# A graph layer's segment sum moved between the linear part and the gates in TensorE's order, into two PSUM banks in turn

## The edit

TensorE does the segment sum of group g-2 after the linear part of group g and before its gates, where it was last in the step. It writes into the banks `ps_s` and `ps_e` in turn, so that it waits for the sum of the group before the last one to be added up. VectorE adds up and makes `vals_lo` ahead of the features' one-hot (`pick`), where the one-hot was first. The diff, cut to its core:

```diff
-        ps_s = ps_s_bank[:, 0:VCOLS]
         ps_e = ps("ps_e", [P, 512])
+        ps_s = [bank[:, 0:VCOLS] for bank in (ps_s_bank, ps_e)]
...
-            def add_up(g, blk):
+            def add_up(g, s, blk):
...
-                dve.tensor_tensor(row, row, ps_s[:, 0:VROW], ALU.add).then_inc(s_acc, 1)
+                dve.tensor_tensor(row, row, ps_s[s][:, 0:VROW], ALU.add).then_inc(s_acc, 1)
...
                     blk = dve.value_load(blk_row[0:1, bass.ds(g - 3, 1)], min_val=0, max_val=BLOCKS)
+                if not (fixed(g) and g < 3):
+                    add_up(g - 3, 1 - s, blk)
+                if not (fixed(g) and g < 2):
+                    low(g - 2, s)
                 if not (fixed(g) and g + 3 >= GROUPS):
                     compare(g + 3, i + (u + 3) // SLOTS, (u + 3) % SLOTS)
-                if not (fixed(g) and g < 3):
-                    add_up(g - 3, blk)
-                if not (fixed(g) and g < 2):
-                    low(g - 2, s)
...
-            def layer2(g, s, f):
+            def linear(g, f):
...
+            def layer2(g, s):
                 pe.wait_ge(s_hid, g * PAIRS + 1)
...
-                if not (fixed(g) and g < 1):
-                    pe.wait_ge(s_acc, g)
+                if not (fixed(g) and g < 2):
+                    pe.wait_ge(s_acc, g - 1)
                 for t in range(TILES):
-                    pe.matmul(ps_s[:, :], leave[:, s, t, :], vals_hi[:, s, t, :], start=(t == 0), stop=False)
-                    last = pe.matmul(ps_s[:, :], leave[:, s, t, :], vals_lo[:, s, t, :],
+                    pe.matmul(ps_s[s], leave[:, s, t, :], vals_hi[:, s, t, :], start=(t == 0), stop=False)
+                    last = pe.matmul(ps_s[s], leave[:, s, t, :], vals_lo[:, s, t, :],
                                      start=False, stop=(t == TILES - 1))
...
-                layer2(g, u % 2, u % 3)
+                linear(g, u % 3)
                 if not (fixed(g) and g < 2):
                     segment(g - 2, u % 2)
+                layer2(g, u % 2)
```

More of the change, by code:

```diff
@@ L934, in _ @@
             leaky(g, 1)
-            add_up(g - 2, blks[0])
+            add_up(g - 2, 1, blks[0])
             low(g - 1, 0)
@@ L939, in _ @@
             low(g, 1)
-            add_up(g - 1, blks[1])
-            add_up(g, blks[2])
+            add_up(g - 1, 0, blks[1])
+            add_up(g, 1, blks[2])
             mean = stat[:, 0, 0:1]
```

## The computation

```python
row, col = (edge_index[0], edge_index[1])
e = jnp.concatenate([x[row], x[col]], axis=-1)
g1 = _lrelu(jnp.einsum('ef,hgf->heg', e, gate_w1))
alpha = _lrelu(jnp.einsum('heg,hog->heo', g1, gate_w2))
a = pos[col][None, :, None] * jnp.exp(alpha)
seg = lambda t: jax.ops.segment_sum(t, row, num_segments=N_NODES)
inv = 1.0 / jax.vmap(seg)(a) + 1e-16
m1 = _lrelu(jnp.einsum('ef,hgf->heg', e, msg_w1))
beta = _lrelu(jnp.einsum('heg,hog->heo', m1, msg_w2))
out_h = jax.vmap(seg)(a * inv[:, row] * beta)
return jnp.mean(out_h, axis=0)
...
h = jnp.maximum(_layernorm(x, axis=-1), 0.0)
x = x + _L0_gnn_ref(h, edge_index, node_vec, ...)
```

## Baseline

| | |
|---|---|
| time, median of 3 runs | 4204.0 us (4198.76 to 4204.55) |
| profiled execution: its own time, span | 4205.05 us, 4203.1 us |
| TensorE / VectorE / ScalarE / GpSimd busy | 90% / 94% / 84% / 68% |
| chain that ended last | PE 89%, DVE 9% |
| 1000 to 4000 us, in the loop | 675 steps; granted clock 1.00; no idle time before TensorE's matmuls |
| VectorE's idle time there | 101.7 us before pick, 44.1 before beta, 23.6 before hid_lo, 4.0 before acc |
| scaled on ScalarE, mean of one | 605 ns |
| beta / vals_lo / pick / acc on VectorE, mean of one there | 696 / 702 / 317 / 427 ns |

### One profiled run, no edit

How to read it: one execution, slowest core, us unless ns; L and a number is a source line. 1 busy time by engine, 2 the same in 40 slices (tenths; PEclk the granted TensorE clock), 3 DMA queues, 4 the chain that set the end, 5 groups by cost and what they waited for, 6 DMA issues and landing times.

```text
span 4203.1 us, 172018 instructions
## 1 busy us (share of the span) xinstructions
PE 3778.6 (90%) x56059; PEld 3473.3 (83%) x56059; DVE 3935.3 (94%) x8135; ACT 3533.0 (84%) x7679; POOL 2877.7 (68%) x3365
## 2 busy tenths in 40 slices
PE   0221799999999999999999999999999999999995
PEld 0111699999999999999999999999999999999995
DVE  9999899999999999999999999999999999999998
ACT  8111699999999999999999999999999999999994
POOL 3300577777777777777777777777777777777773
PEclk9755899999999999999999999999999999999997
DMA  1300222222222222222222222222222222222232
GB/s 36 37 0 0 39 37 37 38 37 37 37 37 37 37 37 38 37 37 38 37 37 37 37 37 37 37 38 37 37 38 37 37 37 37 37 37 37 38 37 28
DMA packets 324384, 147.40 MB, mean 35 GB/s; under 512 B 187705, under 2 KB 297474, under 8 KB 324354
## 3 DMA queue, kind: packets, MB, share of 16 engines
q0 software_dynamic: 53248, 55.48, 12.2%
q1 hardware_dynamic: 270786, 91.55, 10.5%
q10 hardware_dynamic: 320, 0.00, 0.0%
HBM read 140.92 MB, written 5.33 MB: 35 GB/s over the span
## 4 chain that ended last, share of the span: by engine, by line
PE 89%; DVE 9%; ACT 0%; issue 0%; DMA 0%; DVEq 0%; POOLq 0%; POOL 0%; SPq 0%
PE ps_b L1066 13%; PE ps_a L1047 13%; PE ps_a L1049 13%; PE ps_a L1048 13%; PE ps_b L1055 7%; PE ps_b L1057 7%; PE ps_b L1056 7%; PE ps_s L1091 7%; PE ps_s L1092 5%; DVE key L658 3%; DVE key L659 3%; PE ps_x L1034 2%; PE ps_x L1036 2%; PE ps_a L1004 1%; DVE key L672 0%; DVE key L671 0%
## 5 line engine op out<-in xcount | busy, mean ns | idle before, releaser
L453 POOL DMA_INDIRECT rows<-node_d,idx x1664 | 1757.5, 1056 | 402.7 <-issue 304.2
L848 DVE SCALAR_TENSOR_TENSOR hid_lo<-ps_a,hid_hi 128x512 f16<-128x512 f32 x2496 | 1630.5, 684 | 34.5 <-ACT hid_hi L528 18.9
L528 ACT ACTIVATE hid_hi<-ps_a 128x512 f16<-128x512 f32 x2496 | 1390.2, 594 | 22.0 <-PE ps_a L1049 1.4
L1047 PE MATMUL ps_a<-feat,w_src 128*128 128x256 f16 x4992 | 1362.7, 273 | 0.5 <-DVE hid_lo L848 0.5
L1048 PE MATMUL ps_a<-feat,w_dst 128*128 128x256 f16 x4992 | 1362.6, 273 | 0.0
L1049 PE MATMUL ps_a<-feat,w_lo 128*128 128x256 f16 x4992 | 1362.2, 273 | 0.0
L460 POOL TENSOR_TENSOR vals<-beta,vals 128x512 f32<-128x512 f32 x832 | 870.0, 1046 | 504.6 <-DVE vals L866 504.6
L1057 PE MATMUL ps_b<-w_hi,hid_lo 128*128 128x64 f16 (+1 forms) x9984 | 926.0, 184 | 0.0
L1056 PE MATMUL ps_b<-w_lo,hid_hi 128*128 128x64 f16 (+1 forms) x9984 | 922.5, 184 | 0.0
L1055 PE MATMUL ps_b<-w_hi,hid_hi 128*128 128x64 f16 (+1 forms) x9984 | 921.8, 184 | 0.0
L1055 PEld LDWEIGHTS ps_b<-w_hi,hid_hi 128*128 128x128 f16 x9984 | 855.5, 97 | 10.9
(11 more groups left out here) (178 smaller groups left out, 6489.0 us busy)
## 6 DMA issues: line engine op xcount, KB each, us to landing
place_bc<-place_d SPq DMA_DIRECT2D x832, 64.0 KB
rows<-node_d,idx POOLq DMA_INDIRECT x1664
hblk<-hsrc_d SPq DMA_DIRECT2D x832, 32.0 KB
node_d<-node SPq DMA_DIRECT2D x1, 1625.0 KB, 22.3
hsrc_d<-node SPq DMA_DIRECT2D x2, 800.0 KB, 21.6
out_dram<-xc SPq DMA_DIRECT2D x1, 1536.0 KB
splace<-in_src_dram SPq DMA_DIRECT2D x1, 768.0 KB
sdst<-in_dst_dram SPq DMA_DIRECT2D x1, 768.0 KB
```

The costliest lines, as they stand in the source:

```text
L453: pool.indirect_dma_start(out=rows[:, u, t, :], out_offset=None, in_=node_d, in_offset=bass.IndirectOffsetOnAxis(ap=idx[:, u, t:t + 1], ax ...
L528: act.activation(hid_hi[:, s, c, :, :], ps_a[c][:, :, :], ACT.Relu).then_inc(s_hids, 1)
L848: dve.scalar_tensor_tensor(hid_lo[:, s, c, :, :].rearrange("p a g -> p (a g)"), ps_a_flat[c], 0.0, hid_hi[:, s, c, :, :].rearrange("p a g ...
L1047: pe.matmul(o, w1_src[:, 2 * c + k, :], feat[:, f, 0, :], start=True, stop=False)
```

## Measured

The kernel now needs 2.8% more time.

| | before | after |
|---|---|---|
| time, median | 4203.84 us (4 runs) | 4321.14 us (4 runs, 4319.86 to 4322.25) |
| ratio after to before | | 1.0283, 95% interval 1.027 to 1.0295 |
| span of the profiled execution | 4203.1 us | 4319.3 us |
| steps in the loop, 1000 to 4000 us | 675, 4.444 us each | 654, 4.587 us each |

The kernel became slower by 117 us. 832 steps times 0.143 us are 119 us, so the whole difference lies in the loop. The granted clock was 0.96 over the span in both (0.961 and 0.962), and 1.00, the level of 2.4 GHz, from 1000 to 4000 us in both, so the clock has no part in it.

The account below looks back on a forecast made before the run. TensorE was taken to set the pace at 4.44 us a step; hiding 0.09 us in 832 groups saves 75 us, less stalls and VectorE's gaps: 4.37 us a step, a gain of 59 us, so 4145 us, range 4118 to 4190.

Parts of the forecast that it names:

- the length of the ring: Loop step, vals_lo through segment sum, messages and ScalarE to the next beta: 4.25 us, below the new 4.35.
- Beta to vals_lo: VectorE: vals_lo starts 1.40 us after beta, 1.18 with the one-hot behind it.
- The segment sum: TensorE: 0.48 us in the ring, its float32 weight load hidden behind the linear part's 260-column matmuls.
- The handover: From vals_lo on VectorE to TensorE's segment sum: 0.05 us added to the ring.
- The late steps: Once in six steps beta comes 0.15 us later, vals_lo another 0.08; that step stalls some 0.13 us, 0.02 a step.
- Its own slower case: Ring's late form with the load exposed again, 4.57 us, in half the steps: 4.46 average, about 4220 us; slower 0.06.
- TensorE's own saving: Segment sum's float32 weight load, 0.09 us behind the messages' short matmuls, is hidden behind the linear part's: 75 us in 832 groups.
- The prediction's floor for VectorE: VectorE has about 0.26 us of gaps in a step, so it could not go much below 4.3 us.

## Afterwards

### Why the prediction was wrong

The prediction was 4145 us, from 4118 to 4190, and faster with a chance of 0.88. The kernel took 4321 us, 2.8% slower.

**The main cause.** In the new order TensorE's segment sum stands in the middle of the step and waits for `vals_lo` of the same step, and the messages behind it release the next `beta` on VectorE, through ScalarE's `scaled`; behind `beta` comes the next `vals_lo`. That closes a ring once in every step. Its length is 4.54 us in the step of the table below, and 4.59 on average, where TensorE by itself needs 4.36 (most steps of the kernel without the wait), and before the change a step took 4.44. Take the wait away and keep TensorE's order, with the segment sum a group later and three buffers, and the kernel took 4162.1 us, 1.0% faster than before. Shorten the ring on VectorE alone, with `vals_lo` straight behind `beta`, and it took 4202.5 us; lengthen it by the features' one-hot of 0.20 us, and it took 4459.1, in one run.

**The step that failed: the length of the ring.** The prediction named this ring and put it at 4.25 us, below the new 4.35; it was 4.54. Its terms, as predicted and as the kernel after shows them in the step that begins at 2402.97 us:

| from, to | predicted, us | measured, us |
|---|---|---|
| start of beta to start of vals_lo | 1.18 | 1.26 |
| vals_lo | 0.70 | 0.77 |
| handover to the segment sum's first matmul | 0.05 | 0.10 |
| segment sum | 0.48 | 0.56 |
| gates and messages | 1.00 | 1.02 |
| to the next beta | 0.84 | 0.83 |

No term is off by more than 0.08 us, but four are by 0.05 or more, all to the same side, and these four make 0.28 us on a ring of 4.25. Two of the four were to be had beforehand, those of beta to vals_lo and of the segment sum.

- *Beta to vals_lo.* Before the adding up VectorE loads a block number into a register. The prediction took 1.40 us from a step of the trace before, less 0.22 for the one-hot that stood in between, and held the longer distance of 1.48 for an exception of one step in six. It was none: in the six steps from 2401.71 us on the distance before the change was 1.40, 1.48, 1.35, 1.38, 1.47 and 1.49 us, and from 1000 to 4000 us it was 1.45 or more in 321 of 674. 1.48 less 0.22 is the 1.26 that was then measured. Nor does it take a ring that binds: with the segment sum alone put back to the end of the step, the adding up still came 0.89 to 0.95 us behind beta in 619 of 675 steps. Without the load the distance from beta to the adding up was 0.62 us in place of 0.92, and the kernel, which then adds every group to block 0, took 4155.6 us, one run, beside 4199.9 for the kernel before on the same chip. So the 0.30 us of the load decide between slower and faster. The 0.08 us by which this term was missed do not: 4.54 less 0.08 is 4.46, by this estimate still more than the 4.44 of before.
- *The segment sum.* The prediction took the float32 weight load as hidden. Where TensorE waits for `vals_lo`, the load begins only when the wait ends, and 0.08 us of it shows again (0.20 us from the first to the second matmul, then 0.12 and 0.12). The prediction had this only in its sentence on how the time might end slower.
- *The handover* had no row in the prediction. The first weight load started 0.07 us after the end of `vals_lo`, and the first matmul 0.03 us after that.
- *vals_lo* took 0.77 us in this step and 0.72 on average, against 0.70 before. No run was made on why.

**The late steps.** The prediction let a late step stall by 0.13 us, once in six. Six steps from 2402.97 us on took 4.54, 4.70, 4.63, 4.65, 4.49 and 4.52 us, 4.59 on average. VectorE waited for `scaled` before beta at the ends of the three slow ones, by 0.27 or 0.28 us, where before the change one step in six had such a wait. The rows show two reasons; these are of the end of the second step and of the third:
```profile
2411.42 0.60 ACT L570 ACTIVATE scaled<-ps_b 128x520 f32<-128x520 f32 x1 [0.49 <-PE ps_b L1057]
2412.21 0.70 DVE L891 TENSOR_TENSOR beta<-ps_b,scaled 128x520 f32<-128x520 f32 x1 [0.27 <-ACT scaled L570]
...
2413.48 0.70 DVE L875 TENSOR_TENSOR vals_lo<-vals,vals_hi 128x524 fp32r<-128x524 f32 x1
2414.40 0.19 PEld L1093 LDWEIGHTS ps_s<-vals_hi,leave 128*128 128x128 f32 x1 [0.29 <-issue]
```
In the step of 4.70 us the next beta starts 0.79 us behind `scaled`, in place of 0.63. This is the late beta that the prediction had, and it costs its 0.16 us in full. In the steps of 4.63 and 4.65 us the weight load starts 0.22 and 0.24 us after the end of `vals_lo`, in place of 0.07; the prediction had nothing of this, and no run was made on why. Its own slower case had late steps of 4.57 us in one half and the others at TensorE's 4.35, for 4220 us, and it gave all ways of ending slower 0.06. Late steps in one half were right; but no step of the trace from 1000 to 4000 us took less than 4.46 us, as the ring is too long in its early form too.

**What held.** TensorE's own saving was as predicted: behind 260-column matmuls the float32 weight load is hidden. With three buffers most steps took 4.36 us, against 4.44 before, a saving of 0.08 to 0.09 us; the segment sum's first two matmuls follow the last linear one with no gap. The Trainium skill, "TensorE: Matmul & The Clock Gate", section "Weight-path perf modes — Fast Weight Load (FWL) and DoubleRow", says that the fast load of weights is on for 128 weights unless the type is FP32; the trace agrees as far as it goes, with 190 ns for a load of `leave` and 97 ns for one of the float16 weights, but a float32 weight is also twice as many bytes, and no run here tells the two apart. But 75 us of saving in 832 groups would have been too much even without the ring: the kernel with three buffers gained 42 us, as its mean step was 4.39 us. The prediction's floor for VectorE, not much below 4.3 us, was also misread and did no harm: 4.44 less its 0.26 us of gaps is 4.18.

The other parts of the change are out of the question: with the segment sum alone put back to the end of the step, and both the two banks and VectorE's new order kept, the kernel took 4203.7 us, the same as before (ratio 0.999 to 1.0009).

### What to carry to other kernels

When a change makes an engine read something earlier, add up the whole ring from one use of it to the next, over all engines, and set it against the step; where the sum leaves only 0.1 us of 4.4, errors of 0.05 to 0.08 us in a few terms turn the sign, as here. Take each term from many steps and not from one or two: the distance that was held for a rare one stood in half of the steps. Take it for the order of instructions that the change will make, and count the exposed weight load behind a wait and the work of the sequencer between two instructions. If the order is worth having, a third buffer and a distance of one more step takes the wait out: here it turned +117 us into -42 us.

### What was not expected of the hardware

- A load of one number from SBUF into a register for VectorE's next instruction can take 0.3 us out of the engine's stream: 0.92 us from beta to the adding up in the changed kernel, 0.62 without the load (and without the address worked out from it), with 0.21 to 0.25 us of idle time put down to "issue". It is less where beta's data is ready early. In the kernel with three buffers `scaled` ended 0.26 us before beta started, and the adding up came about 0.70 us behind beta in most steps, though about 0.95 in one of six. The form of most steps has the same distance from the start of `scaled` to the adding up as the changed kernel, 1.56 us (2400.61 to 2402.17 there, 2406.88 to 2408.44 here), as if the load ran from the moment that frees beta; this is read from rows, and no run was made on it. The rows with three buffers, where the beta of the first two started at 2401.48 and is named key:
```profile
2400.61 0.61 ACT L570 ACTIVATE scaled<-ps_b 128x520 f32<-128x520 f32 x1
...
2402.17 0.43 DVE L859 TENSOR_TENSOR acc<-acc,ps_s 128x261 f32 x1
...
2410.19 0.69 DVE L891 TENSOR_TENSOR key<-ps_b,scaled 128x520 f32<-128x520 f32 x1
2411.14 0.43 DVE L859 TENSOR_TENSOR acc<-acc,ps_s 128x261 f32 x1 [0.26 <-issue]
```
- A wait of TensorE can be invisible in its matmul rows and plain in those of its weight loads: 5 us of idle time before the segment sum's matmuls, 145 us before their loads (76.2 + 68.6), in 654 steps.
